# A mixture-of-experts stage with its norm, routing, dispatch and return rewritten

## The edit

The norm stage before the mixture stage is gone. Tiles of 128 tokens of `x` are turned on TensorE; VectorE takes mean and variance of the turned rows, ScalarE writes the normed rows, and the logits come from `x` against a router whose column means are taken out. The last of 25 tiles overlaps the one before it by 64 tokens, whose second copies go to spare rows. Each row has two more columns, its token number plus one and its gate. Each expert reads the two columns with its input; VectorE multiplies output and bias with the gate, and GpSimd scatters the result to the token's row of `out_rows`. Vacant slots go to spare rows. `expert_in` and `out_rows` are filled with zeros in `l1_attention`. The next expert's input is turned before the last quarter of the present one's second product. Behind the experts eight plain loads bring `out_rows` back, and TensorE turns them for the addition. Declarations are cut.

```diff
             def body(n, p):
                 wait(sp, h_done, n - 1)
                 sp.dma_start(xi[p][:, :, :], image(x, n)).then_inc(xi_in[p], 16)
+                for rows, width, top in ((expert_in, C + 2, 0), (out_rows, C, 1)):
+                    sp.dma_start(rows[bass.ds(top + n * HW, HW), :].rearrange("(t q) d -> q t d", q=TH),
+                                 blank[:, 0:width].unsqueeze(1).broadcast_to([TH, 2, width])).then_inc(blanked, 16)
+            sp.wait_ge(blank_ready, 1)
             pairs(sp, body)
+            sp.wait_ge(blanked, 16 * 2 * B)
...
-            sp.wait_ge(consts, 1)
-            sp.dma_start(expert_in[0:NT, :].rearrange("(j p) d -> p j d", p=TT),
-                         zero[:, :].unsqueeze(1).broadcast_to([TT, NTILES, C])).then_inc(zeroed, 16)
...
             def body(i):
                 for p in range(2):
                     e = 2 * i + p
                     sp.wait_ge(y_ready, 4 * (e + 1))
-                    sp.dma_start(slots_of(expert_out, e), y[p][:, :, :]).then_inc(y_out[p], 16)
-                    if isinstance(i, int) and i == E // 2 - 1:
-                        continue
-
                     sp.wait_ge(ein_turned, e + 1)
-                    sp.dma_start(ein[p][:, :, :], slots_of(expert_in, e + 2)).then_inc(ein_in[p], 16)
+                    sp.wait_ge(meta_ready, e + 1)
+                    sp.dma_start(ein[p][:, :, :], slots_of(e + 2)).then_inc(ein_in[p], 16)
                     weights(e + 2, p)
             body(0)
             with sp.Fori(1, E // 2 - 1) as i:
                 body(i)
-            body(E // 2 - 1)
-            for b in range(0, B, IMGS):
-                sp.wait_ge(x_done, (b + IMGS) * HW // TT)
+            for p in range(2):
+                sp.wait_ge(y_out[p], 16 * 4 * E // 2)
+            for i in range(NPIECE):
+                sp.dma_start(back[i][:, :, :], out_rows[1 + i * PIECE:1 + (i + 1) * PIECE, :].rearrange("(s p) d -> p s d", p=ST)).then_inc(back_in[i], 16)
+            for i in range(NPIECE):
+                sp.wait_ge(x_done, i + 1)
                 for k in range(KC):
-                    sp.dma_start(y_dram[b:b + IMGS, k * P:(k + 1) * P, :].rearrange("b p t -> p b t"),
-                                 x[:, k, b * HW:(b + IMGS) * HW].rearrange("p (b t) -> p b t", b=IMGS)).then_inc(x_out, 16)
...
+                    sp.dma_start(y_dram[2 * i:2 * i + 2, k * P:(k + 1) * P, :].rearrange("b p t -> p b t"),
+                                 x[:, k, i * PIECE:(i + 1) * PIECE].rearrange("p (b t) -> p b t", b=2)).then_inc(x_out, 16)
+            sp.wait_ge(x_out, 16 * KC * NPIECE)
 
...
+            pool.wait_ge(rows_ready, NG)
+            pool.wait_ge(gate_ready, 1)
             pool.wait_ge(slots_ready, 1)
-            pool.wait_ge(zeroed, 16)
             for j in range(NTILES):
-                pool.wait_ge(rows_ready, j + 1)
                 pool.indirect_dma_start(expert_in[:, :], bass.IndirectOffsetOnAxis(ap=sent[:, j:j + 1], axis=0),
                                         rows[:, j, :], None).then_inc(scattered, 16)
-            pool.wait_ge(scattered, 16 * NTILES)
-            for p in range(2):
...
+            for e in range(E):
+                p = e % 2
+                pool.wait_ge(meta_ready, e + 1)
+                for s in range(4):
+                    pool.wait_ge(y_ready, 4 * e + s + 1)
+                    pool.indirect_dma_start(out_rows[:, :], bass.IndirectOffsetOnAxis(ap=token[p][:, s:s + 1], axis=0),
+                                            y[p][:, s, :], None).then_inc(y_out[p], 16)
 
...
+            for k in range(KC):
+                mm = nc.tensor.matmul(count_ps[:, 0:E], mean_w[:, :], router[:, k, :], start=(k == 0), stop=(k == KC - 1))
+            mm.then_inc(mean_done, 1)
+            nc.tensor.transpose(bank[5][:, 0:E * KF], b1_rows[:, :], ident[0:E * KF, 0:E * KF]).then_inc(b1_turned, 1)
+
+            for g in range(NG):
+                if g == 0:
+                    pe.wait_ge(router_ready, 1)
+                if g == 2:
+                    pe.wait_ge(b1_ready, 1)
+                wait(pe, rows_ready, g - 2)
+                for j in group(g):
+                    t0 = start(j)
+                    for k in range(KC):
+                        mm = nc.tensor.transpose(row_ps(j)[:, k * P:(k + 1) * P], x[:, k, t0:t0 + P], ident[:, :])
+                    mm.then_inc(turned, 1)
+                    for k in range(KC):
+                        mm = nc.tensor.matmul(logit_ps[:, j * E:(j + 1) * E], x[:, k, t0:t0 + P], centred[:, k, :],
+                                              start=(k == 0), stop=(k == KC - 1))
+            mm.then_inc(scored, 1)
+
+            pe.wait_ge(consts, 7)
...
+            def turn_in(p):
+                for k in range(KC):
+                    for s in range(4):
+                        mm = nc.tensor.transpose(t_ps[k][:, s * ST:(s + 1) * ST], ein[p][:, s, k * P:(k + 1) * P], ident[0:ST, 0:ST])
+                mm.then_inc(ein_turned, 1)
+            pe.wait_ge(rows_ready, NG)
+            pe.wait_ge(slots_ready, 1)
+            pe.wait_ge(ein_in[0], 16)
+            turn_in(0)
+
+            def experts(i, last):
                 for p in range(2):
                     e = 2 * i + p
-                    pe.wait_ge(ein_in[p], 16 * (i + 1))
-                    if isinstance(e, int) and e == 0:
...
                     pe.wait_ge(w_in[p], 32 * (i + 1))
                     pe.wait_ge(ein_ready, e + 1)
                     for f in range(KF):
...
                                                   start=(k == 0), stop=(k == KC - 1))
                         mm.then_inc(h_done, 1)
                     for s in range(4):
+                        if s == 3 and not (last and p == 1):
+                            pe.wait_ge(ein_in[1 - p], 16 * (i + 1 + p))
+                            turn_in(1 - p)
                         wait(pe, y_ready, 4 * e + s - 1)
                         for f in range(KF):
                             if s == 0:
...
                             mm = nc.tensor.matmul(y_ps[s % 2][0:ST, 0:C], h[p][:, f, s * ST:(s + 1) * ST], w2[p][:, f, :],
                                                   start=(f == 0), stop=(f == KF - 1))
                         mm.then_inc(y_done, 1)
-            steps(pe, E // 2, experts)
-
...
+            experts(0, False)
+            with pe.Fori(1, E // 2 - 1) as i:
+                experts(i, False)
+            experts(E // 2 - 1, True)
+
+            for i in range(NPIECE):
+                pe.wait_ge(back_in[i], 16)
+                wait(pe, x_done, i - 1)
+                for k in range(KC):
+                    for s in range(4):
+                        mm = nc.tensor.transpose(a_ps[2 * (i % 2) + k][:, s * ST:(s + 1) * ST], back[i][:, s, k * P:(k + 1) * P], ident[0:ST, 0:ST])
+                mm.then_inc(back_turned, 1)
 
...
+            for g in range(NG):
+                js = group(g)
+                a, b = js[0], js[-1] + 1
+                act.wait_ge(var_ready, g + 1)
+                nc.scalar.activation(lnv[:, a:b], mv[:, a:b, 1], ACT.Ln, bias=eps_col[:, 0:1]).then_inc(ln_ready, 1)
+                act.wait_ge(ln_ready, g + 1)
+                nc.scalar.activation(rs[:, a:b], lnv[:, a:b], ACT.Exp, scale=-0.5).then_inc(rs_ready, 1)
+                act.wait_ge(shift_ready, g + 1)
+                for j in js:
+                    ins = nc.scalar.activation(rows[:, j, 0:C], row_ps(j), ACT.Identity, scale=rs[:, j:j + 1], bias=shift[:, j:j + 1])
+                ins.then_inc(rows_ready, 1)
+            act.wait_ge(dist_ready, 2)
             nc.scalar.activation(expd[:, :, :], dist[:, :, :], ACT.Exp).then_inc(exp_ready, 1)
 
-            def experts(i):
...
+            def spread(g):
+                js = group(g)
+                for j in js:
+                    dve.wait_ge(turned, min(j // 2 * 2 + 2, NTILES))
+                    chain.step(nc.vector.bn_stats(stats[:, j, :], row_ps(j)))
+                chain.wait()
+                for j in js:
+                    ins = nc.vector.bn_aggr(mv[:, j, :], stats[:, j:j + 1, :])
+                ins.then_inc(var_ready, 1)
+
+            def shifts(g):
+                js = group(g)
+                a, b = js[0], js[-1] + 1
+                dve.wait_ge(rs_ready, g + 1)
+                nc.vector.scalar_tensor_tensor(shift[:, a:b], mv[:, a:b, 0], -1.0, rs[:, a:b], ALU.mult, ALU.mult).then_inc(shift_ready, 1)
+            for g in range(NG):
+                spread(g)
+                if g > 0:
+                    shifts(g - 1)
+            dve.wait_ge(scored, 1)
...
+            nc.vector.reciprocal(rows[:, :, C + 1], total[:, :]).then_inc(gate_ready, 1)
+
+            dve.wait_ge(consts_in, 48)
 
             def experts(i):
                 for p in range(2):
                     e = 2 * i + p
-                    wait(dve, y_out[p], 16 * i)
+                    dve.wait_ge(ein_in[p], 16 * (i + 1))
+                    wait(dve, y_out[p], 16 * 4 * i)
```

(182 more changed lines are left out.)

95 lines of the change are left out of this document (29 added, 66 removed).

## The program it belongs to

```python
def _ln_t(v, eps=1e-05):
    m = jnp.mean(v, axis=-1, keepdims=True)
    s = jnp.var(v, axis=-1, keepdims=True)
    return (v - m) / jnp.sqrt(s + eps)

def _moe_forward(x, router_w, w1, b1, w2, b2):       # T = 3136, D = 256, E = 8, F = 1024
    ...
    C = max(int(round(CAPACITY_FACTOR * T / E)), MIN_EXPERT_CAPACITY)   # 392
    logits = jnp.einsum('gtd,de->gte', xt, router_w)
    probs = jax.nn.softmax(logits, axis=-1)
    gate = jnp.max(probs, axis=-1)
    idx = jnp.argmax(probs, axis=-1)
    emask = jax.nn.one_hot(idx, E, dtype=x.dtype)
    pos = jnp.cumsum(emask, axis=1) * emask - 1.0
    ...
    expert_inputs = jnp.einsum('gtd,gtec->gecd', xt, dispatch)
    h = jax.nn.relu(jnp.einsum('gecd,edf->gecf', expert_inputs, w1) + b1[None, :, None, :])
    expert_outputs = jnp.einsum('gecf,efd->gecd', h, w2) + b2[None, :, None, :]
    out = jnp.einsum('gecd,gtec->gtd', expert_outputs, combine)   # combine carries the gate

t = t + _L3_ffn_ref(_ln_t(t), ...)
```

## Where the time went without the edit

| what | us |
|---|---|
| median of 3 executions | 2496.89 |
| lowest and highest of them | 2482.84, 2497.84 |
| the profiled execution: its time | 2491.81 |
| the profiled execution: its span | 2490.1 |
| PE busy in the span | 1924.0 |
| DVE busy | 1714.5 |
| ACT busy | 670.6 |
| POOL busy | 461.2 |

### Its profile

The page is one execution under the profiler, slowest core; times in us unless marked ns, Lnnn a source line. Parts: engine busy times, 40 slices in busy tenths (PEclk is TensorE's granted clock), DMA queues, the critical chain, the costliest instruction groups (busy, mean ns, idle before and its releaser), DMA issues. The chain is left out here.

```text
span 2490.1 us, 48756 instructions
## 1 busy us (share of the span) xinstructions
PE 1924.0 (77%) x17712; PEld 1559.4 (63%) x17712; DVE 1714.5 (69%) x7029; ACT 670.6 (27%) x1478; POOL 461.2 (19%) x670
## 2 busy tenths in 40 slices
PE   6585899974678878779778797797786997559991
PEld 3364788853567767668667676686675675236661
DVE  3343666635999999989989989999974775510003
ACT  2342455543212112122121121221211554102210
POOL 2003344320020120220202202102122100130004
PEclk8696999987789989889898898898887999669995
DMA  2103444305300000000000000000002331413313
GB/s 58 30 26 84 106 108 102 92 2 138 73 1 6 1 6 6 2 6 5 2 6 1 6 6 1 6 2 2 1 1 55 86 82 26 146 52 121 113 53 110
DMA packets 86758, 107.70 MB, mean 43 GB/s; under 512 B 26462, under 2 KB 75230, under 8 KB 85790
## 3 DMA queue, kind: packets, MB, share of 16 engines
q1 hardware_dynamic: 81056, 96.62, 14.7%
q0 software_dynamic: 3296, 6.43, 0.9%
q10 hardware_dynamic: 2176, 1.61, 0.2%
HBM read 70.61 MB, written 30.51 MB: 41 GB/s over the span
## 5 line engine op out<-in xcount | busy, mean ns | idle before, releaser
L1611 PE MATMUL peer_out_ps<-peer_g,peer_up 128*128 128x256 f32 (+1 forms) x1664 | 377.9, 392 | 84.7 <-issue 76.8
L1611 PEld LDWEIGHTS peer_out_ps<-peer_g,peer_up 128*128 128x128 f32 x1664 | 325.8, 203 | 133.2 <-issue 84.8
L1576 PE MATMUL peer_x_ps<-peer_xc,peer_dt 128*128 128x256 f32 (+1 forms) x1664 | 355.0, 374 | 26.7 <-DMA peer_up<-in_L_ffn_expert_up_dram 19.1
L1576 PEld LDWEIGHTS peer_x_ps<-peer_xc,peer_dt 128*128 128x128 f32 x1664 | 308.1, 192 | 68.5 <-issue 28.5
L1540 POOL TENSOR_TENSOR peer_g<-peer_g,peer_qt 128x512 f32<-128x512 f32 x96 | 154.1, 1643 | 802.4 <-ACT peer_qt L1702 802.4
L1680 ACT ACTIVATE peer_g<-peer_x_ps 128x512 f32<-128x512 f32 (+1 forms) x208 | 119.1, 572 | 645.3 <-PE peer_x_ps L1576 645.2
L1277 DVE TENSOR_REDUCE l_attn_mx<-l_attn_s_ps 98x4 f32<-98x392 f32 (+1 forms) x320 | 175.0, 560 | 140.9 <-PE l_attn_s_ps L1047 101.0
L1600 PE MATMUL peer_x_ps<-peer_oh_h,peer_oh_a 128*128 128x32 bf16 x3136 | 171.3, 181 | 112.6 <-DVE peer_oh_l L1868 96.6
L1600 PEld LDWEIGHTS peer_x_ps<-peer_oh_h,peer_oh_a 128*128 128x128 bf16 x3136 | 164.9, 99 | 129.8 <-DVE peer_oh_l L1868 64.9
L1861 DVE TENSOR_TENSOR peer_oh_a<-peer_a_t,peer_iota_f 128x8192 bf16<-128x8192 bf16 x49 | 216.6, 4420 | 1.3
L1198 ACT ACTIVATE l_attn_pt<-l_attn_st_ps 98x392 f32<-98x392 f32 x320 | 148.0, 491 | 149.1 <-PE l_attn_st_ps L1060 148.2
(11 more groups left out here) (310 smaller groups left out, 3464.9 us busy)
## 6 DMA issues: line engine op xcount, KB each, us to landing
moe_w<-in_L_ffn_w_dram SPq DMA_DIRECT2D x16, 1024.0 KB, 9.1
l_attn_pieces_q_dram<-l_attn_pieces_q SPq DMA_DIRECT2D x16, 294.0 KB, 4.4
l_attn_pieces_k_dram<-l_attn_pieces_k SPq DMA_DIRECT2D x16, 294.0 KB, 3.1
l_attn_stq<-l_attn_pieces_q_dram SPq DMA_DIRECT2D x16, 294.0 KB
l_attn_stk<-l_attn_pieces_k_dram SPq DMA_DIRECT2D x16, 294.0 KB
peer_g<-n_L_ffn_expert_down_dram SPq DMA_DIRECT2D x8, 512.0 KB, 6.8
peer_up<-in_L_ffn_expert_up_dram SPq DMA_DIRECT2D x2, 2048.0 KB
l_xi<-net_x SPq DMA_DIRECT2D x16, 196.0 KB, 2.4
```

What stands on the lines that cost most here:

```text
L1576: mm = nc.tensor.matmul(x_ps[b][:, jj * CT:jj * CT + cols], dt[:, k, 2 * jp + jj, :], xc[p][:, k, 0:cols], start=(k == 0), stop=(k == KC - 1))
L1611: mm = nc.tensor.matmul(out_ps[:, m * CT:m * CT + cols], up[:, j, m * P:(m + 1) * P], g[:, j, 0:cols], start=(j == 0), stop=(j == J - 1))
```

## Expected

Only the expert loop was taken as throughput-bound, the rest as a serial path of transfers, short vector steps and GpSimd issues. Savings of 27, 7 and 24 us less 2 for blanking gave net 56: 2440 us, range 2415 to 2465.

## Timing with the edit

Run time went down by 2.5%.

With the change the kernel takes 2431.76 us (median of 4; 2424.75 to 2433.71) against 2495.55 us before: a ratio of 0.975, 95% interval 0.971 to 0.979, or 64 us less. The profiled execution after has a span of 2431.3 us; before it was 2490.1, so 58.8 us are to be found in the two traces; the other 5 lie between these two executions and the medians.

A forecast was written before the change was run, and what follows sets the result against it.

The forecast's parts named there:

- Front: Attention's end to first expert: norm and turning folded into one pass, path 85 us instead of 112.8, 27 saved.
- constants and centring: Start of the stretch before the experts: loading constants and centring, 9 us, of which the bias load alone 5.67.
- the pass: Before the experts: seven groups of about 4 us with TensorE, VectorE and ScalarE overlapping, 28 us.
- slot arithmetic: Before the experts, between the seven groups and the scatters: computing slots takes 10 us.
- scatters and landing: Before the experts: 25 scatters at 0.94 plus 0.30 us of issue, 31, not overlapped with row making; 3 to land.
- Experts: Expert loop: turning the next input inside the present one's last quarter hides most of 9 us idle TensorE, 7 saved.
- Tail: Behind the experts: store, 28 gathers and gating go, leaving 38 us against 62.0, 24 saved.
- eight pieces: Return behind the experts: eight pieces at about 2.2 us each, eight transposes taking 1.76.
- output 7: End of the kernel: writing the output takes 7 us of the remaining return.
- 5 of issue stalls: Return behind the experts: some 5 us of issue stalls remain in the 38 us.
- Zero filling: Second stage: blanking two buffers of 3.2 MB moves there, where transfers are light; 2 us charged.
- The strongest counter-case: Second stage: 16 image loads each wait about 4.3 us behind blanking stores, 69 us lost, 2510 us; slower given 0.02.

## Looking back

### Why the forecast of 2440 us was 8 us too high, and where its terms were off

The main cause of the 64 us is that two serial stretches around the experts lost whole steps: 24.3 us in front of them (112.8 to 88.6 us) and 29.3 behind (62.6 to 33.3). Runs of the changed kernel with one step put back show each: with the norm as its own stage the front stretch grew by 32.7 us and the time by 27; with the results stored and gathered back by GpSimd the tail grew by 17.5 and the time by 13.5; with the experts' inputs turned late the time grew by 10. Together that is 51 of the 64 us; the rest was not put back by itself. These are prices of single steps and not shares: the norm alone is more than the front stretch won, as without the folding the new front would be 8.5 us longer than the old (121.3 against 112.8). Its scatters wait for all rows, where the old ones ran beside the making of rows.

Of the 8 us between forecast and result, 3 are in the traces, which save 58.8 us where 56 were forecast; the other 5 lie between the two profiled executions and the medians. That the traces come so near is in part luck, as misses of both signs cancel.

- **Front, 27 us forecast, 24.3 measured.** The terms were constants and centring 9, the pass 28, slot arithmetic 10, scatters and landing 34, the input 4.3. They measured 8.6, 29.5, 13.2, 33.4 and 3.9. The step that failed is the slot arithmetic, sized at 10: VectorE, which makes the shifts for ScalarE between its own steps, waits 1.8 and 1.0 us in it for ScalarE, still busy writing rows. With the norm as its own stage these waits were gone and the slot arithmetic took 10.3 us. Overlapping ScalarE, VectorE and TensorE in the pass came out as forecast, 1.5 us longer: it is as long without its statistics (29.5 us), with TensorE busy 29.50 of 29.60 us, so TensorE sets its pace and the time of the norm stage (33.7 us in the kernel before) really goes.
- **Experts, 7 forecast, 8.7 measured.** The mechanism, the next expert's input turned inside the present one's second product, held: TensorE's idle time in the stage fell from 9.0 to 1.6 us, and with the turning put back late an expert took 26.34 us instead of 25.03.
- **Tail, 24 forecast, 29.3 measured.** This is the largest miss. The terms were scatter 4, load 4.3, eight pieces 17.6, output 7, and 5 of issue stalls; they measured 3.6, 4.4, 13.6, 11.7 and none. The step that failed is the 5 us of stalls, which are as much as the whole tail was off (38 forecast, 33.3 measured). They were carried over from the kernel before, but they come beside GpSimd's indirect transfers: when the gathers were put back, VectorE stood still for 3 to 4.5 us at a time again, and without them it waited at most 0.7 us between two pieces. Pieces and output were both mis-sized, and that their sum came out (25.3 measured, 24.6 forecast) is luck. The pieces follow each other by 1.57 us, TensorE's time for eight transposes, with the additions beside it, where 2.2 had been put. The output had been put at 7 without the loads: from 2402.0 us on, the DMA engines are busy 0.87 of 29.3 us at 220 GB/s, so loads and output share one limit, and the last 11.7 us are what is left of the output when the last piece is done. That a faster TensorE would therefore not end the kernel sooner is argued and was not run.
- **Zero filling, 2 us charged, none measured.** With the filling moved under the weight loads and the first expert the kernel took 2433.6 us, as with it in place. The second part of the network took 102.9 to 107.8 us with the filling in it and 101.0 to 107.7 without, so the 3.5 us that the changed kernel's trace loses up to the end of the last attention are not shown to come from it. The strongest counter-case, image loads waiting 4.3 us each behind the stores, did not happen: ScalarE waited 21.4 us in all for the products of these images, against 16.7 before, and it waited the same 21.4 us in the old kernel with its loops written out, which fills nothing there.
- **A rival that the forecast did not name.** That the gain came from getting rid of VectorE's stalls in loops was open from the trace before, which shows 18 us of them while rows are turned. With those loops written out the kernel before gained 3 to 5 us: these stalls stood beside scatters that took 36 to 39 us either way.

What stays open is what the stalls beside the indirect transfers are. Loops and waits on registers are ruled out for the return, since three stalls stayed with straight code and constant waits.

### What to carry to other kernels

Count the serial steps on both sides of a well-filled loop before tuning the loop: here a norm as its own stage cost 27 us of the kernel's time, and a store with a set of gathers 13.5. A pass that does the next step's work inside the present one takes such a step away. Indirect transfers took GpSimd 0.94 to 0.97 us each, for 98 rows as for 128, and 1.24 to 1.28 with the pause to the next where they follow each other, so issue them where another engine has long work (four per expert under 25 us of products), not behind the last result. A stall on an engine that runs beside a longer stream of issues is worth little (13 us of stalls removed gave 3 to 5); see what the stream takes before removing it.

### What the hardware showed that was not expected

TensorE ran the whole pass at its lower level of 1.2 GHz: in the window from 2113.4 to 2143.0 us it was busy 29.50 of 29.60 us with turning and 8-column products, at a granted clock of 0.50 (the norm stage of the kernel before had 0.74 with TensorE half busy). At the experts, behind 37 us without any product, it is 0.98. Here a row of full busy time was no sign of the upper level.

VectorE stood still for 2 to 5 us at a time beside GpSimd's indirect transfers, in operations that read one operand from SBUF and one from PSUM, as in this stretch of the kernel before (timeline):

```profile
2452.56 1.79 PE L2109 MATMUL moe_a_ps<-net_ident,moe_scaled 112*128 112x112 f32 x8 [3.46 <-issue]
...
2461.82 0.39 DVE L2240 TENSOR_TENSOR net_x<-net_x,moe_a_ps 128x224 f32 x1 [5.21 <-issue]
...
2467.41 0.39 DVE L2240 TENSOR_TENSOR net_x<-net_x,moe_a_ps 128x224 f32 x1 [5.20 <-issue]
```

The transposes that these additions take up had ended at 2454.4 us.

The Trainium skill, page "SBUF — State Buffer", section "Who interferes with whom", says that a VectorE instruction with at most one SBUF input, outside the two-port modes, doesn't contend with GpSimd. By that these additions should not wait for GpSimd's ports; they did wait, 5.2 us each, and no run here shows what for.
